# Embedding bags with an MLP: plain gathers summed on VectorE in place of accumulating gathers, and TensorE's counts and sums in longer groups

### What does this kernel compute?

```python
# r_idx (512, 16, 20) int32; emb (16, 12500, 64) f32; MLP 1024 -> 512 -> 256 -> 1
pooled = jax.vmap(lambda w, i: w[i].mean(axis=1), in_axes=(0, 1), out_axes=1)(emb, idx)
cat = pooled.reshape(B, -1)
h = relu(cat @ W0 + b0)
h = relu(h @ W1 + b1)
out = (h @ W2 + b2)[:, 0]
```

### What was edited?

Every gather is now plain: the 20 gathers of a group write 20 separate rows of one of four slots, without waiting for each other, and group g waits for the sum of group g-4. VectorE sums a slot over its 20 rows with one `tensor_reduce`, at a fixed place in its program: in half number ceil((29g+16)/22), at most 23. The counts get a third pair of PSUM banks, and TensorE's order in a half changes from single counts between hi/mid and lo sums to three bursts of three counts and to sums of up to three pieces of one kind; ScalarE's and VectorE's copies and splits follow that order.

```diff
+    SLOTS = 4
-    ACT_STEPS = (3, 5, 7)
+    BANKS = 3
+    ACT_STEPS = (1, 4, 7)
+    def slot_sums_in(u):
+        return [g for g in range(NG) if min(-(-(29 * g + 16) // 22), NH) == u]
+        rows = sb("rows", [P, SLOTS, J, D], F32)
...
-                if j > 0:
-                    pool.wait_ge(landed, 16 * j)
-                nc.gpsimd.indirect_dma_start(
-                    row, None, emb_rows,
-                    bass.IndirectOffsetOnAxis(ap=idx_rows[:, t - TG0, n, j:j + 1].bitcast(U32), axis=0),
-                    compute_op=ALU.add if j > 0 else ALU.bypass).then_inc(landed, 16)
+            for g, (t, n) in enumerate(GATHERED):
+                if g in OPENS:
+                    pool.wait_ge(gather_idx_made, OPENS[g])
+                if g >= SLOTS:
+                    pool.wait_ge(rows_summed, g - SLOTS + 1)
+                for j in range(J):
+                    nc.gpsimd.indirect_dma_start(
+                        rows[:, g % SLOTS, j, :], None, emb_rows,
+                        bass.IndirectOffsetOnAxis(ap=idx_rows[:, t - TG0, n, j:j + 1].bitcast(U32), axis=0),
+                    ).then_inc(rows_landed[g % SLOTS], 16)
...
+            def sum_slot(g):
+                dve.wait_ge(rows_landed[g % SLOTS], 16 * J * (g // SLOTS + 1))
...
+                nc.vector.tensor_reduce(total, rows[:, g % SLOTS, :, :].rearrange("p j d -> p d j"),
+                                        AX.X, ALU.add).then_inc(rows_summed, 1)
+            for u in range(NH):
...
+                if comparing:
+                    one_hots((u + 2) // 2, (u + 2) % 2)
+                if hb == 1 and counting:
+                    split(t + 1, 2)
+                    split(t + 1, 3)
+                for g in slot_sums_in(u):
+                    sum_slot(g)
+                keep_sum(t, hb, int(t >= TU))
...
+                sum_hi_mid(0)
+                count_burst(0)
+                sum_lo(0)
+                for k in (1, 2, 3):
+                    sum_hi_mid(k)
+                count_burst(1)
+                for k in (1, 2, 3):
+                    sum_lo(k)
+                sum_hi_mid(4)
+                count_burst(2)
+                sum_lo(4)
+                for k in (5, 6):
+                    sum_hi_mid(k)
+                for k in (5, 6):
+                    sum_lo(k)
```

More of the change, by code:

```diff
@@ L22 @@
 ACT = mybir.ActivationFunctionType
+AX = mybir.AxisListType
 F32 = mybir.dt.float32
@@ L46, in embedding_bags_mlp @@
     TG0 = TD - (XB > 0)
+    NG = (T - TD) * BT + XB
+    SLOTS = 4
     CH = -(-V // P)
@@ L58, in embedding_bags_mlp @@
     STEPS = -(-Y // BS)
-    ACT_STEPS = (3, 5, 7)
+    BANKS = 3
+    ACT_STEPS = (1, 4, 7)
     DVE_STEPS = STEPS - len(ACT_STEPS)
     EARLY = 4
-    SPLIT_AFTER = ((1, 3, 5), (1, 3, 5))
-    COUNT_AT = 2
     assert 2 * D == P and BT == 4 and C == 2 and (T - TD) % 2 == 0 and NH in (2 * TD - 1, 2 * TD) and TD % 2 == 0 and NP * PC == CH and PC % 2 == 0
@@ L69, in embedding_bags_mlp @@
     assert (TD - 1) * V + CH * P <= T * V and V * T < 2 ** 24
-    assert STEPS + COUNT_AT <= 2 * NP and len(SPLIT_AFTER[0]) == NP - EARLY and len(SPLIT_AFTER[1]) <= EARLY
+    assert STEPS == 3 * BANKS and NP == 7
     R6_DVE = 4
@@ L81, in embedding_bags_mlp @@
     emb_rows = emb.rearrange("t v d -> (t v) d")
+    GATHERED = [(TD + 2 * c + a, n) for c in range(C) for n in range(BT) for a in range(2)] \
+        + [(TG0, BT - XB + i) for i in range(XB)]
+    OPENS = {2 * BT * c: 2 * c + 2 for c in range(C)} | ({NG - XB: 2 * C + 1} if XB else {})
+    assert len(GATHERED) == NG
+    def slot_sums_in(u):
+        return [g for g in range(NG) if min(-(-(29 * g + 16) // 22), NH) == u]
     with ExitStack() as ctx:
@@ L157, in embedding_bags_mlp, with count_bank @@
         ps_sum = [psum(f"ps_sum{hb}") for hb in range(2)]
[L158 to L161, removed]
+        ps_count = [[psum(f"ps_count{k}_{g}") for g in range(2)] for k in range(BANKS)]
+        ps_turned = ps_count[2]
+        ps_y = ps_count[2][1]
+        def count_bank(t, hb, s):
+            return ps_count[s % 2 if isinstance(t, int) and t == 0 and hb == 0 else s % BANKS]
         ps_h0 = [ps_count[0][0], ps_count[0][1], ps_count[1][0], ps_count[1][1]]
-        INDEX_PARTS = ((0, 2, ps_y), (2, 7, ps_bag), (7, TD, ps_sum[1]))
+        INDEX_PARTS = ((0, 2, ps_sum[1]), (2, 7, ps_count[2][0]), (7, TD, ps_count[2][1]))
         assert M0 == 4 and M1 == 2
@@ L174, in embedding_bags_mlp @@
         gather_idx_made = sem("gather_idx_made")
-        row_landed = [[[sem(f"row_landed{c}_{n}_{a}") for a in range(2)] for n in range(BT)] for c in range(C)]
-        split_row_landed = [sem(f"split_row_landed{i}") for i in range(XB)]
+        rows_landed = [sem(f"rows_landed{i}") for i in range(SLOTS)]
+        rows_summed = sem("rows_summed")
         bags_turned = sem("bags_turned")
@@ L275, in _ @@
                                     base=0, pattern=[[-1, P]], channel_multiplier=1).then_inc(identity_made, 1)
-            def gather(row, landed, t, n, j):
-                if j > 0:
-                    pool.wait_ge(landed, 16 * j)
-                nc.gpsimd.indirect_dma_start(
-                    row, None, emb_rows,
-                    bass.IndirectOffsetOnAxis(ap=idx_rows[:, t - TG0, n, j:j + 1].bitcast(U32), axis=0),
-                    compute_op=ALU.add if j > 0 else ALU.bypass).then_inc(landed, 16)
[L286 to L289, removed]
-                for j in range(J):
[L291 to L296, removed]
+            for g, (t, n) in enumerate(GATHERED):
[3 more added lines that the diff above has]
+                    pool.wait_ge(rows_summed, g - SLOTS + 1)
+                for j in range(J):
+                    nc.gpsimd.indirect_dma_start(
+                        rows[:, g % SLOTS, j, :], None, emb_rows,
+                        bass.IndirectOffsetOnAxis(ap=idx_rows[:, t - TG0, n, j:j + 1].bitcast(U32), axis=0),
+                    ).then_inc(rows_landed[g % SLOTS], 16)
         @block.vector
@@ L404, in keep @@
                 nc.vector.tensor_copy(counts[hb][:, :, 2 * s * BS + 1:2 * (s * BS + n):2],
-                                      ps_count[s % 2][1][:, 0:n * CH].rearrange("p (y h) -> p h y", h=CH)
+                                      count_bank(t, hb, s)[1][:, 0:n * CH].rearrange("p (y h) -> p h y", h=CH)
                                       ).then_inc(kept[1], 1)
@@ L439, in _ @@
             dve.wait_ge(index_q_made, 3)
[L441 to L470, removed]
+            def sum_slot(g):
+                dve.wait_ge(rows_landed[g % SLOTS], 16 * J * (g // SLOTS + 1))
+                if g < NG - XB:
+                    c, n, a = g // (2 * BT), g % (2 * BT) // 2, g % 2
+                    total = bag_rows[:, c, n, a * D:(a + 1) * D]
+                else:
+                    total = split_rows[:, g - (NG - XB), :]
+                nc.vector.tensor_reduce(total, rows[:, g % SLOTS, :, :].rearrange("p j d -> p d j"),
+                                        AX.X, ALU.add).then_inc(rows_summed, 1)
@@ new lines, in _, with keep_burst @@
+            for u in range(NH):
+                t, hb = u // 2, u % 2
+                counting, comparing = u + 1 < NH, u + 2 < NH
+                def keep_burst(b):
+                    for s in range(b * BANKS, b * BANKS + BANKS):
+                        if counting:
+                            keep((u + 1) // 2, (u + 1) % 2, s)
+                keep_burst(0)
+                if hb == 0:
+                    split(t, 4)
+                elif counting:
+                    split(t + 1, 0)
+                keep_burst(1)
+                if hb == 0:
+                    split(t, 5)
+                    split(t, 6)
+                elif counting:
+                    split(t + 1, 1)
+                keep_burst(2)
+                if comparing:
[6 more added lines that the diff above has]
+                keep_sum(t, hb, int(t >= TU))
@@ L472, in _ @@
+            for g in slot_sums_in(NH):
+                sum_slot(g)
             for c in range(C):
@@ L534, in keep @@
                     last = nc.scalar.activation(counts[hb][:, :, 2 * s * BS + g:2 * (s * BS + n) - 1 + g:2],
-                                                ps_count[s % 2][g][:, 0:n * CH].rearrange("p (y h) -> p h y", h=CH),
+                                                count_bank(t, hb, s)[g][:, 0:n * CH].rearrange("p (y h) -> p h y", h=CH),
                                                 ACT.Copy)
@@ L559, in _, with keep_burst, first_half @@
             keep_q(2)
[L561 to L566, removed]
+            def keep_burst(t, hb, b):
+                for s in range(b * BANKS, b * BANKS + BANKS):
+                    keep(t, hb, s)
+            def first_half(t, second_next, half_after):
+                if second_next:
+                    keep_burst(t, 1, 0)
+                split(t, 4)
+                if second_next:
+                    keep_burst(t, 1, 1)
+                split(t, 5)
+                split(t, 6)
```

(54 more changed lines are left out.)

### What does the profiler show before the change?

The page is one execution under the profiler, slowest core; times in us unless marked ns, Lnnn a source line. Parts: engine busy times, 40 slices in busy tenths (PEclk is TensorE's granted clock), DMA queues, the critical chain, the costliest instruction groups (busy, mean ns, idle before and its releaser), DMA issues.

```text
span 805.5 us, 16721 instructions
## 1 busy us (share of the span) xinstructions
PE 572.2 (71%) x6686; PEld 410.1 (51%) x6686; DVE 407.6 (51%) x426; ACT 414.8 (51%) x511; POOL 667.8 (83%) x372
## 2 busy tenths in 40 slices
PE   5999999999999999999999999997000000000038
PEld 5777777777777777777777777773000000000023
DVE  6886778676778777687868687630000000000000
ACT  4877978787878878887878788720000000000002
POOL 7888888888888888888888888888888888888860
PEclk9999999999999999999999999999555555555559
DMA  5354342433433434424243344561122222212210
GB/s 143 63 127 86 62 103 57 107 80 82 103 83 81 104 81 100 88 40 124 64 106 80 83 103 85 108 122 17 17 18 18 18 18 18 17 17 18 18 15 1
DMA packets 65672, 53.91 MB, mean 67 GB/s; under 512 B 52563, under 2 KB 53587, under 8 KB 65652
## 3 DMA queue, kind: packets, MB, share of 16 engines
q1 hardware_dynamic: 15828, 41.82, 17.0%
q0 software_dynamic: 49824, 11.82, 16.5%
HBM read 53.61 MB, written 0.00 MB: 67 GB/s over the span
## 4 chain that ended last, share of the span: by engine, by line
POOL 82%; issue 14%; PE 3%; DMA 0%; DVE 0%; POOLq 0%; ACT 0%
POOL bag_rows L281 74%; POOL split_rows L281 8%; PE ps_count L713 2%; PE ps_sum L741 1%; DMA split_rows<-in_L_rec_emb,idx_rows 0%; POOLq L83 0%; PE ps_y L747 0%; PE ps_sum L708 0%; ACT y L598 0%; DVE choose_y L315 0%; DVE bag_no L302 0%; DVE residue L312 0%; DVE idx_rows L320 0%; DVE bag_f L307 0%; POOL n_no L268 0%
## 5 line engine op out<-in xcount | busy, mean ns | idle before, releaser
L281 POOL DMA_INDIRECT bag_rows<-in_L_rec_emb,idx_rows x320 | 600.2, 1876 | 99.0 <-issue 97.3
L662 PE MATMUL ps_sum<-counts,hi_mid 128*128 128x258 fp8e3 x2254 | 296.8, 282 | 0.0
L662 PEld LDWEIGHTS ps_sum<-counts,hi_mid 128*128 128x128 bf16 x2254 | 206.0, 97 | 63.0 <-issue 10.7
L534 ACT ACTIVATE counts<-ps_count 128x490 int32<-128x490 f32 (+1 forms) x276 | 171.1, 676 | 42.0 <-PE ps_count L631 41.5
L669 PE MATMUL ps_sum<-counts,lo 128*64 128x258 fp8e3 x2254 | 163.5, 283 | 0.0
L699 PE MATMUL ps_y<-identity,bag_rows 128*128 128x128 f32 x8 | 3.1, 487 | 216.5 <-DMA bag_rows<-in_L_rec_emb,idx_rows 216.5
L593 ACT ACTIVATE hi_mid<-ps_count,bias 128x512 f32<-128x512 f32 x4 | 2.8, 688 | 251.3 <-PE ps_count L713 251.3
L404 DVE CAST counts<-ps_count 128x490 int32<-128x490 f32 x138 | 89.7, 651 | 83.9 <-PE ps_count L631 83.4
L669 PEld LDWEIGHTS ps_sum<-counts,lo 128*64 128x64 bf16 x2254 | 112.8, 108 | 29.1 <-issue 16.9
L474 DVE TENSOR_SCALAR gathered_sum<-ps_y 128x512 f32<-128x512 f32 x1 | 0.7, 691 | 236.0 <-PE ps_y L699 236.0
L516 ACT ACTIVATE onehot_h<-onehot_h,worth 128x4312 bf16<-128x4312 bf16 x23 | 89.4, 3889 | 52.3 <-DVE onehot_h L393 52.3
(11 more groups left out here) (56 smaller groups left out, 134.7 us busy)
## 6 DMA issues: line engine op xcount, KB each, us to landing
values<-in_L_rec_emb SPq DMA_DIRECT2D x84, 448.0 KB, 3.7
bag_rows<-in_L_rec_emb,idx_rows POOLq DMA_INDIRECT x320, 3.2
counts<-in_L_rec_W SPq DMA_DIRECT2D x2, 768.0 KB, 9.0
split_rows<-in_L_rec_emb,idx_rows POOLq DMA_INDIRECT x40, 3.2
w<-in_L_rec_W SPq DMA_DIRECT2D x1, 512.0 KB
counts<-in_L_rec_W SPq DMA_DIRECT2D x1, 512.0 KB, 11.2
idx_in<-in_r_idx SPq DMA_DIRECT2D x1, 480.0 KB, 3.9
idx_in<-in_r_idx SPq DMA_DIRECT2D x1, 160.0 KB, 2.5
```

The costliest lines, as they stand in the source:

```text
L281: nc.gpsimd.indirect_dma_start(row, None, emb_rows, bass.IndirectOffsetOnAxis(ap=idx_rows[:, t - TG0, n, j:j + 1].bitcast(U32), axis=0), c ...
L534: last = nc.scalar.activation(counts[hb][:, :, 2 * s * BS + g:2 * (s * BS + n) - 1 + g:2], ps_count[s % 2][g][:, 0:n * CH].rearrange("p (y ...
L662: nc.tensor.matmul(ps_sum[hb][:, 0:BH], hi_mid[:, k, c, :, :].rearrange("p a d -> p (a d)"), count_bytes[hb][:, k * PC + c, 0:F, :], start ...
```

### How long did it take before?

| what | value |
|---|---|
| median of 3 runs (lowest to highest) | 807.92 us (807.2 to 808.68) |
| profiled execution, its time; its span | 807.25 us; 805.5 us |
| busy: PE, DVE, ACT, POOL | 572.2, 407.6, 414.8, 667.8 us |
| granted TensorE clock, mean | 0.862 of full speed |

### What was predicted before the run?

GpSimd's gathers were taken to bound the kernel: 4 us start, 360 times 1.25 = 450 us and 105 us lost, last issue near 560; about 5 and 24 us after it give 589, plus 1.7: 590 us, range 572 to 606.

### Faster or slower?

The kernel now needs 24.0% less time.

The changed kernel takes 614.29 us (median of 4 runs, 612.94 to 616.35) against 808.16 us for the kernel before in the same measurement: ratio 0.7604, 95% interval 0.7582 to 0.7627. That is much faster, and 24.3 us above the 590 us forecast, outside the range of 572 to 606.

The account below looks back on a forecast made before the run.

Parts of the forecast that it names:

- GpSimd's chain bounds the kernel: GpSimd's gathers, one behind the other with about 0.3 us of issue between, set the time; chain of waits 82% POOL.
- The plain gather at 0.95 us plus 0.30 us of issue: On GpSimd, each of 360 plain gathers was to cost 1.25 us when alone, 450 us in all.
- The rival: On GpSimd, plain gathers cost 2.32 us each beside VectorE, as accumulating ones do: about 865 us; slower was given 0.02.
- From the last gather to the end: After the last gather's issue: about 5 us for landing, reduction and turn, then 24 us to the end of the span.
- the loss beside VectorE: Time GpSimd's gathers lose while VectorE is busy, carried over from accumulating to plain gathers: about 105 us over 23 halves.
- The other terms: 4 us of start, 450 us of gathers and issue, 5 and 24 us at the end, 1.7 us beside the span.
- The loss of 4.5 us in each of TensorE's 23 halves: Accumulating gathers lose 0.47 us each, about 9.4 per half of about 22 us; taken as the same for plain ones.
- the longer groups: On TensorE, they save switches in each half, but the dense path then waits for the gathers: counted as nothing.
- a toll per half: The gathers' loss taken as fixed per half whatever the gather: some 4.5 us, 23 times.
- VectorE's sums would not slow the gathers: Reductions fit VectorE's idle time, some 25% of a half; slowing gathers or stalling halves was left to the range.

### Why was the prediction wrong, though the direction and the cause were right?

The main cause of the gain is the plain gather. GpSimd's gathers set the end before and after; a plain one takes 0.945 us where an accumulating one takes 1.55 us, and 342 of 360 changed kind, 207 us. With plain gathers, slots and VectorE's sums alone, in the old order of TensorE and VectorE, the kernel took 595.25 us against 807.86; the new order alone, with accumulating gathers, took 782.23 us; both together 614.29 us. The main cause of the miss is the time that gathers are held beside VectorE, their loss over those 0.945 us: it was put at 105 us and was 131 us.

Point by point:

- That GpSimd's chain bounds the kernel was right. In the changed kernel the last gather ends at 583.76 + 0.94 = 584.7 us, and that is 4.1 us of start, 360 x 0.945 = 340 us, 109 us of issue and 131 us of loss: 584 us. GpSimd waited for VectorE's slot sums for 0.3 us in all.
- The plain gather at 0.95 us plus 0.30 us of issue was right: gathers that were not held took 0.94 to 0.95 us, but for the first of all (1.13 us). The rival, that plain gathers cost the 2.32 us from start to start that accumulating ones took beside a busy VectorE, did not come true: with their holds they took 1.31 us on average, and 0.30 us of issue.
- From the last gather to the end I had 29 us (5 for landing, reduction and turn, 24 for the rest); 612.4 - 584.7 = 27.7 us. Right to 1.3 us.
- The step that failed is the loss beside VectorE, put at 105 us: it is 131 us, 26 us more. The other terms together came out 2 us lower than forecast, so this one is the whole miss of 24 us. It failed in two ways, worth 7 and 19 us.
- The smaller one is a size. The loss of 4.5 us in each of TensorE's 23 halves was read from 400 to 530 us, a window that reaches past VectorE's work: the last one-hot of the kernel before starts at 497 us, and its gathers lost 24.2 us from 400 to 500 us but 3.7 us from 500 to 530. The loss of all its gathers was 119 us, 14 more than I took. Plain gathers in the old order lost 112 us, 7 more than I took, so carrying the loss over to them was nearly right: the 590 us lie 5 us from the 595.25 us measured for that kernel.
- The larger one is a step of reasoning. I counted nothing for the longer groups, because TensorE's counts and sums have to wait for the gathers. TensorE's time was indeed off the path, but the new order also moves VectorE's instructions, and those hold the gathers that set the end: 131 us of loss in the changed kernel, 112 us in the old order, 19 us. With only VectorE's splits (the two-input instructions that cut the table into bf16 parts) set apart again, and TensorE's new order kept, the kernel took 602.12 us, which returns 12 of them; where the other 7 come from stays open.
- The mechanism behind the loss was missing from the forecast, which treated it as a toll per half. A gather that starts under a VectorE instruction with two inputs in SBUF is held until that instruction ends, and then needs 0.82 us more (1.42 us if accumulating). So the loss goes with the length of single instructions and with where the gathers' starts fall. With each one-hot (VectorE's comparisons, 2.38 and 3.08 us long) cut into four instructions, the same work, the loss fell from 131 to 71 us and the kernel took 571.13 us; the end then came from TensorE, whose share of the chain rose from 19% to 61%.
- That VectorE's sums would not slow the gathers was left open in the forecast. They did not: 22 gathers started under a reduction, and none was stretched. The sums did make VectorE wait for rows, 73 us in all, but these waits lie behind the gathers that they wait for, and GpSimd's own waits for the sums came to 0.3 us.

### What carries over to other kernels?

Where one engine's chain sets the end, a change that is off the path for its own engine can still act on the chain, through the instructions of a third engine that it moves: lay the two timelines beside each other before counting it as nothing. In this kernel an indirect gather issued by GpSimd was held by whichever VectorE instruction with two inputs in SBUF it started under, so short instructions cost it less than the same work in long ones (71 against 131 us of loss), and so did splits with PSUM copies between them against splits back to back (118.5 against 131 us). Read such a loss over the whole run, not over a window that reaches past the stage that causes it.

### What did the runs show of the hardware that was not expected?

- The hold ends with the VectorE instruction, to within 0.01 us: all 127 gathers of the changed kernel held under a one-hot or a split ended 0.81 to 0.83 us after the end of that instruction, and the next two-input instruction, already running, did not hold them again. A whole gather takes 0.945 us, so by estimate the hold acts 0.945 - 0.82 = 0.125 us after its start; accumulating ones give 1.55 - 1.42 = 0.13 us.
- Adding in the DMA multiplies packets, not bytes. The queue of the gathers, in the page of before and then of the changed kernel (packets, MB, share of 16 engines):

```profile
q0 software_dynamic: 49824, 11.82, 16.5%
```

```profile
q0 software_dynamic: 11520, 11.82, 10.1%
```

11520 is 32 for each of 360 plain gathers; the kernel before made 49824 for the same 11.82 MB, by estimate (49824 - 18 x 32) / 342 = 144 for each accumulating one.

- A reduction of 1280 values per partition, read with a step of 64 values, took 2.39 us (1.9 ns a value), where the two-input split of 896 values took 1.08 us (1.2 ns a value).
